# First expert layer: experts two by two, 64 rows each, in the two column halves of TensorE

**Profile.** One profiled execution on the slowest core, in us unless ns is written; L12 is line 12 of the kernel. 1 busy time (PEld: TensorE's weight loads), 2 busy tenths in 40 slices (PEclk: granted clock), 3 DMA queues, 4 the chain that ended last, 5 costly groups with the idle time before them and its releaser, 6 DMA issues. The chain is left out here.

```text
span 1220.4 us, 17917 instructions
## 1 busy us (share of the span) xinstructions
PE 1052.0 (86%) x5617; PEld 744.6 (61%) x5622; DVE 778.0 (64%) x1724; ACT 524.2 (43%) x752; POOL 625.3 (51%) x503
## 2 busy tenths in 40 slices
PE   3999899989599999999298799888898888777897
PEld 1454577778477777777055488787773434433575
DVE  6988578628233333332495889996368777787855
ACT  2234544231111111111133478889537776766323
POOL 1000458302557555543410587999478777685242
PEclk9999899855599999999589799999989999989899
DMA  3000003044388999992510111211012111172551
GB/s 117 1 0 1 1 1 137 2 170 151 132 285 296 301 302 307 303 306 94 182 35 1 37 45 43 87 53 36 9 39 69 36 53 35 37 242 72 179 173 42
DMA packets 107987, 134.57 MB, mean 110 GB/s; under 512 B 30240, under 2 KB 76040, under 8 KB 107792
## 3 DMA queue, kind: packets, MB, share of 16 engines
q1 hardware_dynamic: 92720, 112.68, 28.4%
q0 software_dynamic: 15200, 21.04, 5.3%
HBM read 135.03 MB, written 27.45 MB: 133 GB/s over the span
## 5 line engine op out<-in xcount | busy, mean ns | idle before, releaser
L2347 POOL TENSOR_TENSOR am<-CT,qb 128x1024 f32<-128x1024 f32 x128 | 302.2, 2385 | 29.5 <-ACT PT L2376 17.4
L2369 ACT ACTIVATE PS<-adb,ab 128x1024 f32<-128x1024 f32 x128 | 143.1, 1118 | 89.4 <-DVE am L2474 88.2
L2474 DVE TENSOR_TENSOR am<-PS,am 128x1024 f32<-128x1024 f32 x128 | 156.4, 1222 | 37.3 <-ACT PS L2369 30.2
L2468 DVE CUSTOM_DVE_ANT_0 masked<-PS,mask 128x1024 f32<-128x1024 f32 x128 | 156.2, 1220 | 32.4 <-issue 30.6
L2580 PE MATMUL PS<-PT,h 128*65 128x512 f32 x256 | 122.8, 611 | 36.6 <-ACT PT L2376 25.1
L1232 DVE COPY yo<-PS 128x512 f32<-128x512 f32 x64 | 44.3, 691 | 168.5 <-PE PS L1170 163.1
L2567 PE MATMUL PS<-h,PT 128*128 128x129 f32 x1024 | 128.0, 283 | 22.0 <-ACT PT L2376 12.2
L2376 ACT ACTIVATE PT<-am,as 128x1024 f32<-128x1024 f32 x128 | 145.2, 1134 | 0.3 <-DVE am L2474 0.3
L2567 PEld LDWEIGHTS PS<-h,PT 128*128 128x128 f32 x1024 | 121.1, 196 | 30.5 <-issue 18.2
L1197 ACT ACTIVATE hT<-PS,b1T 128x128 f32<-128x128 f32 x128 | 40.0, 363 | 214.8 <-PE PS L1162 195.7
L1162 PE MATMUL PS<-xgT,w1r 128*128 128x128 f32 x1024 | 125.8, 276 | 0.0
(11 more groups left out here) (426 smaller groups left out, 1777.9 us busy)
## 6 DMA issues: line engine op xcount, KB each, us to landing
w2r<-in_L_ffn_W SPq DMA_DIRECT2D x64, 512.0 KB
w1r<-in_L_ffn_W SPq DMA_DIRECT2D x64, 512.0 KB
adb<-a_scratch SPq DMA_DIRECT2D x16, 512.0 KB, 4.0
qb<-q_scratch SPq DMA_DIRECT2D x14, 512.0 KB, 3.8
wc<-in_L_gnn_W SPq DMA_DIRECT2D x4, 1024.0 KB, 9.2
w1x<-in_L_ffn_W SPq DMA_DIRECT2D x2, 2048.0 KB, 11.0
w2x<-in_L_ffn_W SPq DMA_DIRECT2D x2, 2048.0 KB, 9.3
w1x<-in_L_ffn_W SPq DMA_DIRECT2D x7, 512.0 KB, 5.4
```

The lines of the kernel that those rows point to most:

```text
L2347: pool.tensor_tensor(am[:, k % RING, :], CT[:, s, :], qb[:, hd % 2, :], ALU.add).then_inc(s_sum, 1)
L2369: act.activation(RELU, adb[:, hd % 2, :], ACT.Relu, bias=ab[:, s, hd:hd + 1]).then_inc(s_relu, 1)
L2468: dve.tensor_tensor_reduce(masked[:], wide(row_bank(hd)), mask[:, t, :], 1.0, -3.0e38, ALU.subtract, ALU.max, mrow[:, hd % 2, t:t + 1]).th ...
L2474: dve.tensor_tensor(am[:, k % RING, :], RELU, am[:, k % RING, :], ALU.add).then_inc(s_all, 1)
```

**Starting point.**

| what | value |
|---|---|
| time, median of 3 runs (lowest to highest) | 1220.93 us (1220.03 to 1222.17) |
| profiled execution, its span in the trace | 1220.4 us |
| TensorE matmuls, busy | 1052.0 us, 86% |
| VectorE / ScalarE / GpSimd, busy | 778.0 / 524.2 / 625.3 us |
| DMA, mean over the span | 110 GB/s, 134.57 MB |
| W1 product (L1162) / W2 product (L1170), TensorE busy | 125.8 us in 1,024 / 120.3 us in 256 |

**Reference program.**

```python
def _L0_ffn_ref(x, Wg, bg, W1, b1, W2, b2, gamma, beta):
    B, S, D, H, E, K = (2, 1024, 512, 256, 64, 2)
    probs = softmax(x @ Wg + bg, axis=-1)
    topk_vals, topk_idx = top_k(probs, K)
    sparse_w = sum(one_hot(topk_idx, E) * topk_vals[..., None], axis=-2)
    h = relu(einsum('bsd,edh->bseh', x, W1) + b1)
    expert_out = einsum('bseh,ehd->bsed', h, W2) + b2
    out = einsum('bse,bsed->bsd', sparse_w, expert_out) + x
    mu = out.mean(-1, keepdims=True)
    var = ((out - mu) ** 2).mean(-1, keepdims=True)
    return (out - mu) * rsqrt(var + EPS) * gamma + beta
...
x = x + _L0_gnn_ref(_layernorm(x), edge_index, ...)
x = x + _L0_ffn_ref(_layernorm(x)[None], ...)[0]
x = x + _L1_gnn_ref(_layernorm(x), edge_index, ...)
x = x + _L1_ffn_ref(_layernorm(x)[None], ...)[0]
```

**Change tried.** Experts are worked on two by two. The first 64 rows of an expert form a block; of a pair of experts one block lies on partitions 0 to 63 and the other on 64 to 127, with one gather and one store for both. Rows beyond 64 form further blocks of 64: eight such later blocks (four more pairs) always run behind the 32 first pairs, each with weights of its expert loaded again, and a loop counted at run time takes what is left. In both products the rows are now the stationary operand and the weights stream: 64 rows by 256 columns of W1 and 64 rows by 512 columns of W2, one expert in columns 0 to 63 of the array and the other in 64 to 127. The bias is added by a matmul with K = 64. As the inner values now come out by row, two transposes and a second ScalarE copy turn them for the W2 product. The weights are laid out so that each partition reads one run of 4 KB of each of W1 and W2 of an expert, a pair is loaded by one transfer of 1 MB for W1 and one of 1 MB for W2, and W1 is reloaded as soon as the W1 product of the pair four before is done. The step is fully unrolled (36 pairs); before it was a loop over eight. In the routing the tables of the later blocks are made with one row for each expert, and a small matmul spreads them to all partitions.

```diff
-        NB0 = NX0 + (N * TOPK) // (P + 1)
+        CAP = P // 2
+        LATER = 8
+        NO0 = (N * TOPK) // (CAP + 1)
+        XP = (NX0 + LATER) // 2
...
+                    vectors.products(pe, V_AHEAD, V_SLOTS)
+                    pe.wait_ge(s_slots, 1)
+                    pe.matmul(PS[:, 3, P:P + 3 * NO0], onec[0:X0, :].to_broadcast([X0, P]),
+                              slots[:].rearrange("e a j -> e (a j)"), start=True, stop=True).then_inc(s_slotp, 1)
+                    vectors.products(pe, V_SLOTS, len(vectors.chunks))
...
-        s_w0, s_w1 = ([lasting(f"x{n}_w{j}") for j in range(WR)] for n in (0, 1))
-
-        def load_weights(sp, W1_d, W2_d, one, j, s_w):
-            sp.dma_start(w1r[:, j, :, :], W1_d[one].rearrange("o (k p) h -> p (o k) h", p=P)).then_inc(s_w[j], 16)
-            sp.dma_start(w2r[:, j, :, :], W2_d[one].rearrange("o (k p) h -> p (o k) h", p=P)).then_inc(s_w[j], 16)
+        PAIRS0 = WR // 2
+        s_w1r, s_w2r = ([lasting(f"x0_{n}_{j}") for j in range(PAIRS0)] for n in ("w1", "w2"))
+        W1_d, W2_d = ins["L0_ffn_W1"], ins["L0_ffn_W2"]
+
+        def load_w1(sp, experts, at, n, s):
+            sp.dma_start(w1r[:, at:at + n, :, :].rearrange("p o k h -> p o (k h)"),
+                         W1_d[experts].rearrange("o (p k) h -> p o (k h)", p=P)).then_inc(s, 16)
+
+        def load_w2(sp, experts, at, n, s):
+            sp.dma_start(w2r[:, at:at + n, :, :].rearrange("p o k h -> p o (k h)"),
+                         W2_d[experts].rearrange("o (p k) h -> p o (k h)", p=P)).then_inc(s, 16)
...
+        def halves():
+            return [(h, slice(h * CAP, (h + 1) * CAP)) for h in range(2)]
+
+        def stepped(v, k):
+
+            return v.rearrange("r (p k) -> r k p", k=k)
+
+        def loaded(i):
+
+            g = i // PAIRS0
+            return 32 if g == 0 else 32 + 16 * g if i < NX0 // 2 else 32 + 16 * (NX0 // WR - 1) + 32
+
...
+                def fetch(i):
+                    wait(pool, s_t, i - 3)
+                    pool.indirect_dma_start(xg[:, i % 4, :], None, xs_dram[0][0:N * TOPK, :], bass.IndirectOffsetOnAxis(
+                        rowsi[:, i:i + 1], 0), bounds_check=N * TOPK - 1, oob_is_err=False).then_inc(s_xg[i % 4], 16)
+
+                def store(i):
+                    pool.wait_ge(s_ym, i + 1)
+                    pool.indirect_dma_start(ys_dram[0][0:N * TOPK, :], bass.IndirectOffsetOnAxis(rowsi[:, i:i + 1], 0),
+                                            yo[:, i % 4, :], None, bounds_check=N * TOPK - 1, oob_is_err=False
+                                            ).then_inc(s_ys[i % 4], 16)
+
...
+                for i in range(PAIRS0, XP):
+                    at = i % PAIRS0 * 2
+                    if i < NX0 // 2:
+                        sp.wait_ge(s_h, i - PAIRS0 + 1)
+                        load_w1(sp, slice(2 * i, 2 * i + 2), at, 2, s_w1r[i % PAIRS0])
+                        sp.wait_ge(s_y, i - PAIRS0 + 1)
+                        load_w2(sp, slice(2 * i, 2 * i + 2), at, 2, s_w2r[i % PAIRS0])
+                        continue
+                    for h, _ in halves():
+                        n = 2 * i + h - NX0
+                        e = bass.ds(sp.value_load(r0["owni"][0:1, n:n + 1], min_val=0, max_val=NX0 - 1), 1)
+                        sp.wait_ge(s_h, i - PAIRS0 + 1)
+                        load_w1(sp, e, at + h, 1, s_w1r[i % PAIRS0])
+                        sp.wait_ge(s_y, i - PAIRS0 + 1)
+                        load_w2(sp, e, at + h, 1, s_w2r[i % PAIRS0])
...
+                def turn(i):
+                    pe.wait_ge(s_xg[i % 4], (i // 4 + 1) * 16)
+                    wait(pe, s_tm, i - 1)
+                    for k in range(KD):
+                        mm = pe.transpose(PS[:, i % 2, k * P:(k + 1) * P], stepped(xg[:, i % 4, :], KD)[:, k, :], ident[:])
+                    mm.then_inc(s_t, 1)
+
+                def hidden(i):
+                    wait(pe, s_hm, i - 1)
+                    for h, own in halves():
+                        e = 2 * i + h
+                        one = ident[0:NX0, e:e + 1] if e < NX0 else r0["c0"][:, e - NX0:e - NX0 + 1]
+                        pe.matmul(PS[own, 2 + i % 2, 0:H], one.to_broadcast([NX0, CAP]), b1s[:], start=True, stop=False)
+                    pe.wait_ge(s_w1r[i % PAIRS0], loaded(i))
+                    pe.wait_ge(s_tm, i + 1)
+                    for k in range(KD):
+                        for h, own in halves():
+                            mm = pe.matmul(PS[own, 2 + i % 2, 0:H], xgT[:, i % 2, k, own],
+                                           w1r[:, i % PAIRS0 * 2 + h, k, :], start=False, stop=(k == KD - 1))
+                    mm.then_inc(s_h, 1)
+
+                def hidden_turned(i):
+                    pe.wait_ge(s_hm, i + 1)
+                    wait(pe, s_htm, i - 1)
                     for c in range(HC):
+                        mm = pe.transpose(PS[:, 6 + i % 2, c * P:(c + 1) * P], stepped(hb[:, i % 2, :], HC)[:, c, :], ident[:])
+                    mm.then_inc(s_ht, 1)
+
+                def output(i):
+                    pe.wait_ge(s_w2r[i % PAIRS0], loaded(i))
+                    pe.wait_ge(s_htm, i + 1)
+                    wait(pe, s_ym, i - 1)
+                    for c in range(HC):
+                        for h, own in halves():
+                            mm = pe.matmul(PS[own, 4 + i % 2, :], hT[:, i % 2, c, own],
+                                           w2r[:, i % PAIRS0 * 2 + h, c, :], start=(c == 0), stop=(c == HC - 1))
+                    mm.then_inc(s_y, 1)
+
+                pe.wait_ge(s_b1, 16)
+                turn(0)
+                for i in range(XP):
+                    if i + 1 < XP:
+                        turn(i + 1)
+                    hidden(i)
+                    if i:
+                        output(i - 1)
+                    hidden_turned(i)
+                output(XP - 1)
+
+            @block.scalar
+            def _(act):
+                for i in range(XP):
+                    act.wait_ge(s_h, i + 1)
+                    wait(act, s_ht, i - 1)
+                    act.activation(hb[:, i % 2, :], PS[:, 2 + i % 2, 0:H], ACT.Relu).then_inc(s_hm, 1)
+                    act.wait_ge(s_ht, i + 1)
+                    wait(act, s_y, i - 1)
+                    act.copy(hT[:, i % 2, :, :].rearrange("p c n -> p (c n)"), PS[:, 6 + i % 2, 0:H]).then_inc(s_htm, 1)
+
```

More of the change, by code:

```diff
@@ L738, in _, with routing @@
                     mm.then_inc(s_sum, 1)
-        def routing(name, X0, K, logits_w, bias_d, b2_d, flat, NB, xs, xln, xT, sb, prefetch, vectors=None):
+        def routing(name, X0, K, logits_w, bias_d, b2_d, xs, xln, xT, sb, prefetch, vectors):
             s_w, s_log, s_logm, s_exp, s_pick = (sem(f"{name}_{k}") for k in ("w", "logits", "moved", "exp", "pick"))
-            s_rank, s_pos, s_jt, s_sc, s_behind = (sem(f"{name}_{k}") for k in ("rank", "pos", "jtab", "scattered", "behind"))
+            s_rank, s_pos, s_sc, s_behind = (sem(f"{name}_{k}") for k in ("rank", "pos", "scattered", "behind"))
             s_chain, s_lead, s_gate = sem(name + "_chain"), sem(name + "_lead"), sem(name + "_gate")
@@ L756, in routing @@
             G, MG, pos, posi = sb["G"], sb["MG"], sb["pos"], sb["posi"]
-            jtab, c0, c1, own, owni, start, starti = (
-                sb[k] for k in ("jtab", "c0", "c1", "own", "owni", "start", "starti"))
+            c0, c1, bycol, col, slots, late = (sb[k] for k in ("c0", "c1", "bycol", "col", "slots", "late"))
+            owni, lowni, lstarti = sb["owni"], sb["lowni"], sb["lstarti"]
             b2s = sb["b2s"]
-            NO = NB if flat else NB - X0
-            LOGP = P.bit_length() - 1
-            V_FIRST, V_AHEAD = 5, 7
+            LOGC = CAP.bit_length() - 1
+            s_slots, s_slotp = sem(name + "_slots"), sem(name + "_slot_sums")
+            V_FIRST, V_AHEAD, V_SLOTS = 5, 7, 12
             with nc.Block() as block:
@@ L793, in _ @@
                         mm.then_inc(s_log, 1)
-                    if vectors is not None:
-                        vectors.products(pe, V_FIRST, V_AHEAD)
+                    vectors.products(pe, V_FIRST, V_AHEAD)
                     pe.wait_ge(s_pick, 1)
@@ L814, in _ @@
                 def _(act):
[L815 to L818, removed]
+                    for t in range(NT):
                         act.wait_ge(s_ready, t + 1)
@@ L821, in _ @@
                                        accum_out=sm[:, t:t + 1]).then_inc(s_exp, 1)
-                    if vectors is not None:
-                        vectors.move(act, V_FIRST, len(vectors.chunks))
+                    vectors.move(act, V_FIRST, len(vectors.chunks))
                     act.wait_ge(s_tw, 1)
@@ L841, in _ @@
                         link(dve.tensor_reduce(nm[:, t:t + 1], lg[:, t, :], X, ALU.max))
-                        if K == 1:
-                            link(dve.max(top[:, t, :], lg[:, t, :]))
```

(215 more changed lines are left out.)

193 lines of the change are left out of this document (5 added, 188 removed).

**Predicted.** Transfers were to bound the expert step: 75.5 MB in 213 to 230 us, with first pair and last product about 228 us against 252, so 24 us off and routing nothing, giving 1197 us, range 1170 to 1228.

**Effect.** The kernel now needs 3.0% less time.

The changed kernel takes 1183.95 us (median of 4 runs, 1182.75 to 1188.69) against 1220.48 us, the median of 4 runs of the kernel before: a ratio of 0.9702, 95% interval 0.9675 to 0.9728, or 36.5 us less. The forecast was 1197 us. The profiled execution of the changed kernel took 1188.69 us, its span is 1187.0 us.

The account below looks back on a forecast made before the run.

Parts of the forecast that it names:

- the halves run side by side, and a pair takes 5.1 us: Expert step on TensorE: overlapping products 3.9 us, plus transposes and change-over, make 5.1 us a pair, 184 us in all.
- The rival of the forecast: Expert step: halves don't overlap, a pair takes 8.9 us, the step 320 us, the kernel 1289 us; chance of slower 0.19.
- transfers then set the end: Expert step: with TensorE at 184 us, moving 75.5 MB of weights and rows takes longer, 213 to 230 us.
- what the transfers can move: DMA engines in the expert step: 328 to 354 GB/s at a full share, no clear gain from longer runs.
- the ends of the step: Expert step: first pair before the transfers and last product behind them, within a step of about 228 us.
- the routing counted as nothing: Routing before the expert step: its chain is shortened and given a matmul, together counted as no change in time.
- The forecast's sign: Whole kernel: faster, with chance 0.76, against 0.05 same and 0.19 slower.

**Why the time fell by 36.5 us where 24 were forecast.**

**The cause.** TensorE set the pace of the expert step: 7.89 us for two experts, without a pause. With two experts in the two column halves a pair takes 5.09 us, 183 us for 36 pairs, and the step becomes bound by the transfers of the weights, at 403 GB/s where 305 had been asked for. It takes 205.6 us instead of 252.6. Of these 47 us, 31 came without longer runs and 16 hang on the runs of 4 KB: with pairs and halves kept and the weights in runs of 1 and 2 KB the step took 221.7 us and the kernel 1203.69. Long runs of W1 in the old one-by-one step gave nothing (1227.03 us in one run, against 1220 to 1226). So the halves open the room, and the runs fill it further.

**Right: the halves run side by side, and a pair takes 5.1 us.** The forecast built 5.1 us from 3.9 us of products that overlap, transposes and change-over; 5.09 were measured, with eight W2 instructions in 1.89 us, as long as four had taken. The Trainium skill, "TensorEngine Tiling (Array Packing)", section "Key Properties", says that separate tiles can execute in parallel; the trace agrees (those eight instructions in 1.89 us). The rival of the forecast, no overlap and 8.9 us a pair, did not come: even with all of one half ahead of all of the other in the program a pair took 6.00 us.

**Right: transfers then set the end.** TensorE rested 17.6 of 144 us in the middle of the step, waiting for W1.

**Wrong: what the transfers can move.** The forecast divided GB/s by the DMA share (305 by 0.93, 280 by 0.79), took 328 to 354 GB/s as the ceiling, and saw no gain in longer runs. That term is what failed: 75.5 MB were to take 213 to 230 us, and at the measured 403 GB/s they need 187. Two parts of the error can be told apart. With the old run lengths the step in pairs moved 365 GB/s, at a share of 1.06: the share neither grew in proportion to the rate nor stopped at 1. Transfers of 1 MB instead of 512 KB don't explain it, as that step still moved 369 GB/s when only transfers of 512 KB were left. And the long runs raised 365 to 403. The Trainium skill, "DMA: Bandwidth & Descriptors", section "Why small descriptors are slow (HBM only)", tells of a fixed cost of about three cycles for each packet. For half of the bytes at 1 KB and half at 2 KB against all at 4 KB that makes some 5%, an estimate from that page. Measured were 10% (403 against 365 GB/s), and the measurement decides; where the rest comes from is not shown.

**Too small: the ends of the step.** The step was put at transfers plus some 7 us, and the 205.6 us measured are 187 plus some 18. The stream of weights starts 2.6 us after the first product and moves 390 GB/s on average over the next 189 us, below the 403 of its middle. Then it thins out, to 103 GB/s at 528 to 530 us; the last pair's W1 product starts at 532.24 us, and the step ends 6.5 us later.

**Wrong: the routing counted as nothing.** The forecast put the routing's new small matmul at nothing, but the routing became 3.3 us longer, because TensorE waits 4.88 us at that matmul, in the middle of other products of the routing, for a table from VectorE. With the matmul moved behind these products the routing was as short as before (62.8 us); the kernel's time could not be told apart (1186.44 us).

**Not foreseen and not explained.** Between the last W2 product and the next stage lie 11.9 us instead of 7.4, and 11.8 or 11.9 in the traces of the three other runs with pairs; in the later part of it, from 543.5 to 550.4 us, neither an engine nor a DMA queue shows any work. And the rest of the program took 636.4 us in the profiled execution against 632.6. The same code took 635.0 us in the run with the small matmul moved and 634.6 in the old step with long runs of W1, so this figure differs by some 2 us between executions anyway.

The forecast's sign held, and so did its two steps that the halves run side by side and that the transfers then set the end. That its size came out near was luck, as terms of opposite sign missed together: the step gave 47 us instead of 24, and some 9 were lost right before and behind it.

**What to carry to other kernels.**

Where rows of an operand fill only half of the 128, put two independent matmuls into the two column halves and issue them turn and turn about: here two experts cost 5.09 us of TensorE instead of 7.89, and 6.00 with the halves in blocks. Don't take the room left on the DMA engines from the busy share: at a share of 0.93 and 305 GB/s there was still room for 365 to 369 GB/s with the same run lengths, once TensorE asked for more. Lay weights so that each partition reads one long run when transfers are the limit (403 against 365 GB/s here); where TensorE was the limit, long runs of W1 gave nothing.

**What the hardware showed that was not expected.**

- One core drew 403 GB/s for 144 us, with 4 KB runs for the weights and 2 KB rows beside them. The share read 1.02 then, and 1.06 at 365 GB/s with short runs.
- With all of one half ahead of all of the other in the program, the two column halves did not keep the program's order between them: a W2 instruction started 0.64 us ahead of the last W1 instruction, which stands before it (444.77 and 445.41 us).
- A wait can cost more than itself. After a wait of 2.45 us for W1 the two products behind it took 2.74 and 2.83 us instead of 1.95 and 1.89. The granted clock was 1.00 up to 425.6 us and 0.50, half of full speed, from 427.6 to 429.6:

```profile
425.68 2.74 PE L1115 MATMUL PS<-w1r,xgT 128*64 128x256 f32 x16 [2.45 <-DMA w1r<-in_L_ffn_W]
...
428.20 2.83 PE L1132 MATMUL PS<-w2r,hT 128*64 128x512 f32 x8
```
